# The first feed-forward norm moved into the selective scan's block

**Profile.** How to read it: one execution, slowest core, us unless ns; L and a number is a source line. 1 busy time by engine, 2 the same in 40 slices (tenths; PEclk the granted TensorE clock), 3 DMA queues, 4 the chain that set the end, 5 groups by cost and what they waited for, 6 DMA issues and landing times. The chain is left out here.

```text
span 786.4 us, 8273 instructions
## 1 busy us (share of the span) xinstructions
PE 554.9 (71%) x2238; PEld 344.7 (44%) x2238; DVE 518.1 (66%) x836; ACT 344.4 (44%) x587; POOL 432.9 (55%) x346
## 2 busy tenths in 40 slices
PE   6781675777666778279998565999588823877772
PEld 3220221222222226156766433888357612666561
DVE  3576999999999963823333253999959645333333
ACT  4767543343443416223333245788643521322322
POOL 2162899897998961147777303886200002677760
PEclk9895699999999897579999957999799965999995
DMA  4000645334443407711111223100000010111115
GB/s 124 4 7 17 132 110 119 93 95 120 105 102 92 116 27 220 218 32 49 52 51 48 76 63 126 36 0 0 0 1 1 14 42 20 38 54 48 51 48 167
DMA packets 43976, 53.40 MB, mean 68 GB/s; under 512 B 6305, under 2 KB 28897, under 8 KB 43553
## 3 DMA queue, kind: packets, MB, share of 16 engines
q1 hardware_dynamic: 38944, 42.70, 20.0%
q0 software_dynamic: 4992, 10.23, 4.3%
HBM read 44.39 MB, written 8.52 MB: 67 GB/s over the span
## 5 line engine op out<-in xcount | busy, mean ns | idle before, releaser
L1079 PE MATMUL PS<-prod,ident 128*128 128x512 f32 x256 | 133.6, 652 | 38.7 <-POOL prod L1144 34.3
L1144 POOL TENSOR_TENSOR prod<-st,cs 128x1024 f32<-128x1024 f32 x64 | 149.1, 2357 | 17.3 <-DVE st L1183 17.3
L1183 DVE TENSOR_TENSOR_SCAN st<-PS,st,db 128x512 f32<-128x512 f32 x128 | 155.4, 1264 | 0.0
L1115 ACT ACTIVATE PS<-delta,a_neg 128x512 f32<-128x512 f32 x128 | 88.1, 691 | 118.8 <-DVE st L1183 115.1
L539 POOL DMA_INDIRECT xb_f<-h_rows_f,src_f x78 | 75.8, 971 | 60.5 <-DVE src_f L636 37.4
L547 POOL DMA_INDIRECT y_rows_f<-ob_f,dest_f x78 | 77.1, 988 | 47.8 <-DVE ob_f L663 29.5
L446 PE MATMUL PS<-expert_w,xt_f 128*128 x312 | 102.1, 451 | 0.0
L1079 PEld LDWEIGHTS PS<-prod,ident 128*128 128x128 f32 x256 | 49.6, 204 | 99.2 <-POOL prod L1144 53.2
L504 ACT ACTIVATE sg_f<-PS 128x352 f32<-128x352 f32 (+1 forms) x78 | 33.1, 424 | 119.8 <-PE PS L446 119.8
L658 DVE TENSOR_TENSOR hid_f<-sg_f,PS 128x352 f32<-128x352 f32 (+1 forms) x78 | 36.8, 471 | 70.0 <-PE PS L446 49.9
L446 PEld LDWEIGHTS PS<-expert_w,xt_f 128*128 128x128 f32 x312 | 55.6, 199 | 14.2 <-issue 1.2
(11 more groups left out here) (272 smaller groups left out, 1021.3 us busy)
## 6 DMA issues: line engine op xcount, KB each, us to landing
cs<-bc_rows SPq DMA_DIRECT2D x64, 256.0 KB, 3.5
bb<-bc_rows SPq DMA_DIRECT2D x20, 256.0 KB, 4.2
yb_f<-y_rows_f SPq DMA_DIRECT2D x16, 256.0 KB, 5.0
expert_w<-in_w SPq DMA_DIRECT2D x2, 1408.0 KB, 8.0
expert_w<-in_w SPq DMA_DIRECT2D x4, 512.0 KB, 9.5
h_rows_f<-rows_f SPq DMA_DIRECT2D x8, 256.0 KB, 2.3
expert_w<-in_w SPq DMA_DIRECT2D x2, 1024.0 KB, 6.0
xb_f<-h_rows_f,src_f POOLq DMA_INDIRECT x78, 2.5
```

The lines of the kernel that those rows point to most:

```text
L1079: mm = pe.matmul(bank(Y_BANK + j), ident[:], prod[:, n % RP, j, :], start=(n == 0), stop=(n == NS - 1))
L1115: act.activation(bank(DA_BANK + (n % RA) * HV + j), delta[:, j, c * CH:(c + 1) * CH], ACT.Exp, scale=a_neg[:, j, n:n + 1]).then_inc(da_rea ...
L1144: pool.tensor_tensor(prod[:, n % RP], st[:, n], cs[:, n % RC, :].unsqueeze(1).broadcast_to([P, HV, CH]), ALU.mult).then_inc(prod_ready, 1)
L1183: dve.tensor_tensor_scan(st[:, n, j, :], bank(DA_BANK + (n % RA) * HV + j), db[:, n % RB, j, :], initial=st[:, n, j, CH - 1:CH], op0=ALU.m ...
```

**Timings so far.**

| | before |
|---|---|
| device time, median of three | 784.73 us |
| profiled execution: its time, its span | 788.17 us, 786.4 us |
| 234 to 285 us (last part of the scan), 51 us: busy PE, DVE, ACT, POOL | 37.78, 49.99, 20.06, 47.16 us |
| last scan instruction ends, GpSimd's last product ends | 286.21, 288.75 us |
| norm: one VectorE pass of a chunk (L158, L163) | 0.69 us |
| norm: one ScalarE pass of a chunk (L173, L177, L182) | 0.63, 0.69, 0.62 us |
| norm: modulation of the first chunk (L187) | 0.80 us |
| mean of four chunks, L143: 8 matmul instructions | 3.67 us |
| turning h into rows, L410: 16 transposes | 3.27 us |
| copy of one chunk of rows out of PSUM, L489 | 0.60 us |
| granted TensorE clock, 300 to 305 and 310 to 315 us | 1.00, 0.50 |
| DMA rate, 300 to 305 and 310 to 315 us | 394 and 0 GB/s |
| DMA rate, 320 to 325 and 330 to 335 us | 350 and 16 GB/s |
| index of the first gather ready (L636 ends), first gather starts | 331.59, 331.88 us |

**Task.**

```python
# layer 0; x is (1, 2048, 128)
h = _layernorm(x, axis=-1) * (1 + ca) + sa
x = x + ga * _L0_attn_ref(h, ...)          # selective scan: 16 states, 256 inner channels
h = _layernorm(x, axis=-1) * (1 + cb) + sb # the norm that the change moves
x = x + gb * _L0_ffn_ref(h, ...)           # top 2 of 8 experts

# inside the scan, for each token
h = dA_t * h + dBu_t
y = einsum('bdn,bn->bd', h, C_t)
# behind it: y * silu(res), then y @ W_out + b_out

# inside the MoE
logits = xt @ Wg.T
scores = softmax(logits)
w, idx = top_k(scores, 2)
```

**Change tried.** The separate norm block is gone. Behind each chunk of x finished among the next chunk's states (chunks 0 to 2), TensorE centres it with one matmul by (identity - mean), ScalarE copies the result into h and squares it, TensorE makes the variance, and ScalarE raises it by Ln and Exp, at fixed states of the next chunk. Behind the last scan VectorE multiplies these three chunks by their inverse deviations and ScalarE modulates them; chunk 3 goes through all the steps there, with the logits and the transposes of the other chunks placed between. The rows of h are stored in the scan's block too, which now waits for those stores. The expert weights' loads and the zeroing of their tail move to the start of the MoE's block, ahead of the attention weights' loads. The routing reads its logits from a PSUM bank filled in the scan's block.

In the scan's block and where the blocks are called:

```diff
+        class Normed:
+
+
+            def __init__(self):
+                self.h_ready = sem("h0_ready")
...
 
-            def __init__(self, tag, layer, on, norm, rows_bank, logit_bank, ring=2):
+            def __init__(self, tag, layer, on, norm, rows_bank, logit_bank, ring=2, rows=None):
                 self.layer, self.norm, self.ring = layer, norm, ring
                 self.rows_bank, self.logit_bank = rows_bank, logit_bank
                 self.dram = nc.dram_tensor(f"h_rows_{tag}", (T, P), F32, kind="Internal").ap()
-                self.rows = sb(f"rows_{tag}", [P, ring, TPC, P], on=on)
+                self.rows = sb(f"rows_{tag}", [P, ring, TPC, P], on=on) if rows is None else rows
                 self.rows_psum = sem(f"rows_psum_{tag}")
                 self.rows_ready = sem(f"rows_ready_{tag}")
                 self.rows_stored = [sem(f"rows_stored_{tag}_{k}") for k in range(NC)]
...
@@ -1010,6 +995,8 @@
                 RA, RB, RC, RP, RBB = 2, 4, 4, 4, 2
                 LAG, AHEAD = 4, 3
                 YG_AT, PROJECT_AT, X_AT, BIAS_AT = 1, 4, 6, 4
+
+                CENTRE_AT, COPY_AT, SQUARE_AT, VAR_AT, LOG_AT, POWER_AT = 8, 9, 10, 12, 13, 15
                 POOL_N = [4, 6, 9, 11, 14]
                 DVE_N = [n for n in range(NS) if n not in POOL_N]
...
+                rows0 = RowsOut("f0", 0, ctx, Normed(), lambda c: DA_BANK + c, None, ring=NC,
+                                rows=delta[:, 0, :].rearrange("p (c t d) -> p c t d", c=NC, t=TPC))
+                rows0.logit_psum_at = bank(B_BANK)[:, 0:NT * NE].rearrange("p (t e) -> p t e", e=NE)
+
+                def toks(c):
+                    return slice(c * CH, (c + 1) * CH)
+
+                def dev(c):
+
+                    return delta[:, 1, toks(c)]
...
@@ -1058,6 +1064,10 @@
                             sp.dma_start(cs[:, k % RC, :],
                                          bc_dram[NS + n, tok].partition_broadcast(P)
                                          ).then_inc(c_loaded[k % RC], 16)
+                    for c in range(NC):
+                        rows0.store(sp, c)
+                    for done in rows0.rows_stored:
+                        sp.wait_ge(done, 16)
 
                 @block.tensor
                 def _(pe):
@@ -1083,10 +1093,28 @@
                     def project(c):
                         pe.wait_ge(yg_ready, c + 2)
                         pe.wait_ge(x_added, c + 1)
+                        if c > 0:
+                            pe.wait_ge(log_ready, c)
                         for j in range(HV):
                             mm = pe.matmul(bank(O_BANK), w_out[:, j, :], yg[:, j, :],
                                            start=(j == 0), stop=(j == HV - 1))
                         mm.then_inc(o_ready, 1)
+
+                    def centre(c):
+                        pe.wait_ge(x_added, c + 2)
+                        pe.matmul(bank(O_BANK), centre_w[:], x[:, toks(c)],
+                                  start=True, stop=True).then_inc(xc_psum, 1)
+
+                    def variance(c):
+                        pe.wait_ge(squared, c + 1)
+                        pe.wait_ge(xc_copied, c + 1)
+                        pe.matmul(bank(O_BANK), mean_w[:], dev(c), start=True, stop=True).then_inc(var_psum, 1)
+
+                    def logits_of(c):
+                        pe.wait_ge(rows0.norm.h_ready, c + 1)
+                        for t in range(c * TPC, (c + 1) * TPC):
+                            pe.matmul(bank(B_BANK)[:, t * NE:(t + 1) * NE], h[:, t * P:(t + 1) * P], wg[:, 0, :],
...
@@ -1098,15 +1126,54 @@
                                 add_y(c - 1, NS - LAG + n)
                             if n == PROJECT_AT and follows:
                                 project(c - 1)
+                            if n == CENTRE_AT and follows:
+                                if c == 1:
+                                    pe.wait_ge(centre_made, 1)
+                                centre(c - 1)
+                            if n == VAR_AT and follows:
+                                variance(c - 1)
 
                     for c in range(NC):
                         chunk(c, c > 0)
                     for n in range(NS - LAG, NS):
                         add_y(NC - 1, n)
+                    rows0.turn(pe, 0)
                     project(NC - 1)
+                    logits_of(0)
+                    centre(NC - 1)
+                    rows0.turn(pe, 1)
+                    logits_of(1)
+                    variance(NC - 1)
+                    rows0.turn(pe, 2)
+                    logits_of(2)
+                    rows0.turn(pe, 3)
+                    logits_of(3)
 
                 @block.scalar
                 def _(act):
+                    act.preload_act_table_set("natural_log_exp_and_others")
+
+                    def take_centre(c):
+                        act.wait_ge(xc_psum, c + 1)
+                        act.activation(h[:, toks(c)], bank(O_BANK), ACT.Copy).then_inc(xc_copied, 1)
+
+                    def square(c):
+                        act.wait_ge(xc_psum, c + 1)
+                        act.activation(dev(c), bank(O_BANK), ACT.Square).then_inc(squared, 1)
+
+                    def log_variance(c):
+                        act.wait_ge(var_psum, c + 1)
+                        act.activation(dev(c), bank(O_BANK), ACT.Ln, bias=ln_eps[:]).then_inc(log_ready, 1)
+
+                    def power(c):
+                        act.wait_ge(log_ready, c + 1)
+                        act.activation(dev(c), dev(c), ACT.Exp, scale=-0.5).then_inc(rstd_ready, 1)
+
+                    def modulate(c):
+                        act.wait_ge(normed, c + 1)
+                        act.activation(h[:, toks(c)], h[:, toks(c)], ACT.Identity, bias=mod[:, 0, 3:4],
+                                       scale=mod[:, 0, 4:5]).then_inc(rows0.norm.h_ready, 1)
+
                     for c in range(NC):
...
@@ -1117,6 +1184,25 @@
                                                scale=a_neg[:, j, n:n + 1]).then_inc(da_ready, 1)
                             if c == 0 and n == BIAS_AT:
                                 act.activation(x[:], x[:], ACT.Identity, bias=ga_b[:]).then_inc(x_biased, 1)
+                            if c > 0 and n == COPY_AT:
+                                take_centre(c - 1)
+                            if c > 0 and n == SQUARE_AT:
+                                square(c - 1)
+                            if c > 0 and n == LOG_AT:
+                                log_variance(c - 1)
+                            if c > 0 and n == POWER_AT:
+                                power(c - 1)
+                    for c in range(NC - 1):
+                        modulate(c)
+                    rows0.take_rows(act, 0)
+                    take_centre(NC - 1)
+                    square(NC - 1)
+                    rows0.take_rows(act, 1)
+                    log_variance(NC - 1)
+                    power(NC - 1)
+                    rows0.take_rows(act, 2)
+                    modulate(NC - 1)
+                    rows0.take_rows(act, 3)
 
                 @block.gpsimd
                 def _(pool):
@@ -1193,14 +1279,23 @@
                                 dve.wait_ge(x_biased, 1)
                                 add_x(c - 1)
 
+                    def norm(c):
+                        dve.wait_ge(rstd_ready, c + 1)
+                        dve.tensor_tensor(h[:, toks(c)], h[:, toks(c)], dev(c), ALU.mult).then_inc(normed, 1)
+
+                    dve.tensor_tensor(centre_w[:], ident[:], mean_w[:], ALU.subtract).then_inc(centre_made, 1)
                     input_term(0, 0)
                     for c in range(NC):
                         chunk(c, c > 0, c == NC - 1)
+                    for c in range(NC - 1):
+                        norm(c)
                     gate_y(NC - 1)
                     add_x(NC - 1)
+                    norm(NC - 1)
+            return rows0
...
@@ -1236,9 +1331,6 @@
             issue(sp, loads0[:2])
             sp.wait_ge(w0_zero, 1)
             issue(sp, loads0[2:])
-
-        layernorm("f0", 0, 3, 4, beside=dict(sp=load_weights, pool=zero_tail,
-                                             pe_end=lambda pe, h_ready: logits(pe, h_ready, 0)))
...
         ]
-        moe("f0", 0, H0, 1e-20, False, 5, *weights0, s_w0, 16 * len(loads0), loads=attention_loads)
+        moe("f0", 0, H0, 1e-20, False, 5, *weights0, s_w0, 16 * len(loads0), loads=attention_loads,
+            given=rows0, opening=dict(sp=load_weights, pool=zero_tail))
```

In the MoE's block, for which both callers now give the rows (the separate function that made the logits is deleted):

```diff
@@ -386,10 +381,8 @@
 
                 @block.sync
                 def _(sp):
-                    for c in range(0 if given else NC):
-                        sp.wait_ge(rows_ready, c + 1)
-                        sp.dma_start(h_rows[c * CH:(c + 1) * CH].rearrange("(t p) d -> p t d", p=P),
-                                     rows[:, c * TPC:(c + 1) * TPC, :]).then_inc(rows_stored, 16)
+                    if opening:
```

(57 more changed lines are left out.)

**Predicted.** VectorE bounds the scan; the serial stretch around the block boundary sets the end. 784.7 - 5.5 (shorter stretch) + 0.2 (centring matrix) + 0.5 (loads) = 779.9, leaned to 779.5 us, range 775.5 to 784.0.

**Outcome.** Run time went down by 0.77%.

| | before | after |
|---|---|---|
| device time, median of 13 runs each | 785.88 us | 781.29 us |
| ratio after to before | | 0.9923, 95% interval 0.9901 to 0.9946 |
| profiled execution, span | 786.4 us | 781.9 us |
| last scan's end to the routing's first operation | 26.42 us | 19.78 us |
| x of the last chunk ready to the same point | 17.76 us | 11.08 us |

The kernel became faster by 0.77%, which is 6.0 us of 785.88; the interval reaches from 4.2 to 7.8 us. The medians alone differ by 4.6 us. The prediction was 779.5 us, within 775.5 to 784.0.

The account below looks back on a forecast made before the run.

Parts of the forecast that it names:

- the serial stretch between the last scan and the routing: Around the block boundary: from x of the last chunk to the routing, 17.8 us before, 12.3 after, so 5.5 us less.
- Nothing booked within the scan: In the scan: chunks 0 to 2's two matmuls and four ScalarE passes fit TensorE's and ScalarE's gaps, costing nothing there.
- The centring matrix at the scan's start: At the scan's start: making this matrix costs 0.2 us.
- The chain of chunk 3: Behind the last chunk's x: only chunk 3's steps, store and block boundary remain, together 12.3 us.
- Centring: First step of chunk 3's chain: four logit matmuls and the centring matmul, 1.9 us.
- The row copy of chunk 2: In chunk 3's chain, behind Ln and Exp: the waiting copy of rows 2 costs 0.4 us.
- The transposes: In chunk 3's chain, after product and modulation: four transposes take 0.9 us.
- store and boundary: End of chunk 3's chain: store waited for inside the block, about 2.6 us, and block boundary, 0.3.
- The three early products: Behind the last scan: VectorE's products for chunks 0 to 2, 2.1 us, fit before the gate.
- The 0.5 us allowed for loads running into the first gathers: At the routing's first gathers: attention loads behind the later expert loads move onto them; 0.5 us allowed.
- the clock might be full in the shorter tail: Behind the last scan: a possibly full TensorE clock, for which the forecast leaned from 779.9 to 779.5 us.
- The strongest rival: At first gathers: loads landing 10 us late make TensorE wait some 10 us, giving 789 us; slower overall had chance 0.05.

**Why the prediction was right, and where its terms were off.**

The prediction said that the serial stretch between the last scan and the routing sets the end there, that three of four chunks leave it, that nothing is paid for this within the scan, and that the kernel gets about 5 us faster. That is what happened, though several terms of its sum were off, in both directions. The kernel takes 0.9923 of the time before (interval 0.9901 to 0.9946), 6.0 us less, because the time from the last chunk's x to the routing's first operation fell from 17.76 to 11.08 us.

The main cause has two halves, and with either alone the kernel is no faster than before the change. ScalarE and VectorE have only chunk 3's norm left behind x, and TensorE has only chunk 3's transposes and logits left behind chunk 3's h. With the norm steps of chunks 0 to 2 put back behind the last scan, the stretch from the last scan to the routing was 25.91 us and the time 0.9995 of before. With the transposes and logits of these chunks put behind chunk 3 instead, it was 26.31 us and 1.0015. The kernel after has 19.78 us, the one before 26.42. With both put back in the merged block the stretch was 28.33 us and the kernel slower than before (1.0054), so the merged block with the norm in its new form gains nothing by itself. The TensorE clock is a part of the second half: the logits of chunks 0 to 2 now run at full clock, eight matmuls in 0.96 us against 1.72 at half. By estimate that part is about 3 us, as 32 such matmuls took 6.83 us in one trace and 4.03 in another in which the clock rose.

Point by point:

- "Nothing booked within the scan" was right. From the first scan to the last it took 207.86 us before and 207.85 after. The centring matrix at the scan's start was put at 0.2 us; the last piece ahead of the first scan took 12.31 us against 12.23.
- The chain of chunk 3 was put at 12.3 us and measured 11.08. Centring was put at 1.9 with four logit matmuls ahead of it and took 1.18, because those matmuls had run beside VectorE's addition to x. The row copy of chunk 2, put at 0.4 as a wait in ScalarE's queue, cost nothing, as it ran beside VectorE's product. The transposes took 1.18 instead of 0.9, at a granted clock of 0.50 (four took 0.60 us at 1.00). The other terms came within 0.25 us: copy and square 1.12 (1.35), variance 1.18 (1.2), Ln and Exp 1.39 (1.4), product and modulation 1.57 (1.6), row copy 0.63 (0.65), store and boundary 2.83 (2.9).
- The three early products were put at 2.1 us in a gap of 4.6. They took 4.40, and the gate started only 0.33 us behind them. The term was off by a factor of two, and only the gap's size kept it off the path. The first product took 3.20 us. VectorE's product of two SBUF operands waited for GpSimd's products: it ended 0.55 us behind the last of them, and with the three moved behind that one the longest of the four took 0.69 us. The Trainium skill, page "SBUF — State Buffer", section "Who interferes with whom", says that a VectorE instruction with two SBUF inputs contends with a GpSimd instruction that reads SBUF. The trace agrees: 3197 ns beside them, at most 692 ns without.
- The 0.5 us allowed for loads running into the first gathers was not paid, but for 0.15. The gathers landed in 4.0 us instead of 2.5, but TensorE began its first gathered block 25.94 us into the routing, 25.79 before, idle for the last 8.25 us in a place where the code loads its registers.
- The forecast leaned 0.4 us lower because the clock might be full in the shorter tail. That came true in part: it was 1.00 from 289.48 to 298.18, and the logits of chunks 0 to 2 ran at it. It then fell to 0.50 at about 304.2, in a wait of 1.78 us for chunk 3's h, and the last transposes, which lie on the chain, ran at the lower clock. With filler matmuls ahead of the logits in the kernel before, the clock fell in the middle of them and the stretch shortened by only 1.23 us.
- The strongest rival, that the expert and attention loads hold weights and rows back until TensorE waits some 10 us, did not occur. The last expert load was issued by 319.24 and such loads landed within 9.8 us, so all were there by about 329, and TensorE began its first gathered block at 335.20.

The predicted median of 779.5 is 1.8 us under the measured 781.29, while the predicted saving of 5.2 us is 0.8 us less than the 6.0 of the ratio. The kernel before itself was at 785.88 us in the runs beside it, and not at the 784.73 that the sum started from. The stretch shortened by 6.64 us where the sum had 5.5. That the median fell so near the forecast is in part luck: these differences partly cancel, and the runs of one kernel scatter over 9 us (776.81 to 785.82 after the change).

**What to carry to other kernels.**

When work sits in a serial stretch between two blocks, list for each engine what it still has to do behind the last input. Taking one engine's share away gains only what the next engine's share allows: here ScalarE's and TensorE's each held the stretch at about 26 us, and only both together brought it to 19.8. The small logit matmuls placed between larger ones ran at TensorE's full clock here (eight in 0.96 us); before the change all 32 ran in a row at half of it (6.99 us). Finished chunks can be carried through everything but the steps that need the busiest engine, and those steps fit into the wait for the last product; when that wait is beside GpSimd's work, count on VectorE's two-operand products waiting for it. Judge such a change by the stretch between two events of the trace when the total scatters more than the effect.

**What the hardware showed that was not expected.**

- A VectorE product of 512 columns with both operands in SBUF took 3.20 us beside GpSimd's products and 0.69 us without them. It got no turn between one GpSimd product and the next. The scans beside the same GpSimd products, with one operand in PSUM, stayed at 1.26 us each, and GpSimd's products did not slow down (2358 ns mean before 2357).
- The granted TensorE clock fell from 1.00 to 0.50 while TensorE, busy for 1.48 of 1.50 us, worked through matmuls of 8 output columns; before them 512-column matmuls had run at 1.00, and its last waits were 0.46 and 0.17 us. In the kernel with both halves put back it rose from 0.50 to 1.00 behind 16 transposes, 0.8 us into 32 such matmuls, which then took 4.03 us instead of 6.83. What tells the two apart stays open.
- Code ahead of the scan that the change leaves as it was took 78.35 us up to the first scan in the kernel before and 81.63 in the one after; in the kernel before with filler matmuls behind the scan it took 81.31. One execution against one other can differ by 3 us for that alone.
